# Audio tower on one core: the softmax exponent one step later, transposes of P two steps behind, K's cast behind the band's copy, reciprocals of the sums spread as fp16 halves

## The edit

- `TURN = 2`: TensorE transposes unit u at step u+2 (before: u+1), ScalarE copies it there. ScalarE's exponent of unit u moves from step u to step u+1. The steps that follow a pair move by one with it: reciprocals, products with v and spreading, the copy of the spread sums, the last product. `STEPS` becomes 29 (28).
- `NP = 4`: four buffers for P and `nmax` (two). VectorE's minimum of unit s waits for the transposes of unit s-4, and no longer for an exponent.
- ScalarE's cast of K moves from its own slot to the next one, behind that slot's q, v and band copies; VectorE's low half of K moves from one slot after to two.
- The reciprocals are split into two fp16 parts, scaled by `CS` = 2048: one reciprocal, one scaling into the high part, one operation for the low part (linked), and `spread_sums` makes two fp16 matmuls, accumulated, against an fp16 identity where it made one fp32 matmul. The copy of the sums divides by `CS`. ScalarE makes the fp16 identity once in the setup.
- The planner's numbers: `STEP_US` 2.6 (2.9), slots of the paired plan 9 and 14 (7 and 12).
- To make room in memory, the base of the slots is kept once and broadcast over the three token groups.

```diff
-STEPS = UNITS + 4
+TURN = 2
+NP = 4
+STEPS = UNITS + TURN + 3
...
-    return 0.45 * (s < UNITS and s % 2 == 0) + 0.32 * (1 <= s <= UNITS) + 2.5 * (pair_at(s, 2) is not None)
+    return 0.45 * (s < UNITS and s % 2 == 0) + 0.32 * (TURN <= s < UNITS + TURN) + 2.5 * (pair_at(s, TURN + 1) is not None)
...
-STEP_US, CONV_US = 2.9, 0.077
-weight_of = [24, 4, 4] + [7 if use else 12 for use in PROJ] + [max(2, (STEP_US - step_load(s)) / CONV_US) for s in range(STEPS)]
+STEP_US, CONV_US = 2.6, 0.077
+weight_of = [24, 4, 4] + [9 if use else 14 for use in PROJ] + [max(2, (STEP_US - step_load(s)) / CONV_US) for s in range(STEPS)]
...
             def spread_sums(w, g):
                 for j in range(J):
-                    for r in range(2):
-                        last = mm(w[r * DH:(r + 1) * DH, j * A:(j + 1) * A],
-                                  prec[:, 2 * g + r, j:j + 1].to_broadcast((A, DH)), ident[0:A, 0:A])
+                    for x in range(2):
+                        for r in range(2):
+                            last = mm(w[r * DH:(r + 1) * DH, j * A:(j + 1) * A],
+                                      prec_hl[:, x, 2 * g + r, j:j + 1].to_broadcast((A, DH)), ident_h[:, :],
+                                      start=(x == 0), stop=(x == 1))
...
-                    if ro.a is not None and 1 <= s <= UNITS:
-                        pe.wait_ge(p_ready.h, p_ready.at(ro.a, s))
-                        step(ro, ("T", s - 1), lambda w: turn_p(w, s - 1))
+                    if ro.a is not None and TURN <= s < UNITS + TURN:
+                        u = s - TURN
+                        pe.wait_ge(p_ready.h, p_ready.at(ro.a, u + 1))
+                        step(ro, ("T", u), lambda w: turn_p(w, u))
...
-                    if ro.a is not None and name == "k":
-                        act.wait_ge(k_summed.h, k_summed.at(ro.a, n + 1))
-                        act.activation(K[:, 0, n, :], th[:, n % 2, :], ACT.Copy).then_inc(k_hi_ready.h, 1)
                     if ro.a is not None and name == "v":
...
                     if ro.tm is not None and r in MIX_AT:
                         tok_band(ro.tm, MIX_AT[r])
+                    name, n = PROJ[r - 1] or (None, 0)
+                    if ro.a is not None and r > 0 and name == "k":
+                        act.wait_ge(k_summed.h, k_summed.at(ro.a, n + 1))
+                        act.activation(K[:, 0, n, :], th[:, n % 2, :], ACT.Copy).then_inc(k_hi_ready.h, 1)
...
-                    if ro.a is not None and s < UNITS:
-                        h, j = unit(s)
-                        act.wait_ge(nmax_ready.h, nmax_ready.at(ro.a, s + 1))
-                        act.activation(Pm[:, s % 2, :], Pm[:, s % 2, :], ACT.Exp, bias=nmax[:, s % 2:s % 2 + 1],
-                                       scale=-1.0, accum_out=psums[:, h, j:j + 1]).then_inc(p_ready.h, 1)
                     if ro.a is not None and 1 <= s <= UNITS:
                         u = s - 1
+                        (h, j), n = unit(u), u % NP
+                        act.wait_ge(nmax_ready.h, nmax_ready.at(ro.a, u + 1))
+                        act.activation(Pm[:, n, :], Pm[:, n, :], ACT.Exp, bias=nmax[:, n:n + 1],
+                                       scale=-1.0, accum_out=psums[:, h, j:j + 1]).then_inc(p_ready.h, 1)
+                    if ro.a is not None and TURN <= s < UNITS + TURN:
+                        u = s - TURN
                         bank = wait_full(act, ro, ("T", u))
...
-                        if s >= 2:
-
-                            dve.wait_ge(p_ready.h, p_ready.at(ro.a, s - 1))
-                            wait_full(dve, ro, ("T", s - 2))
-                        dve.tensor_tensor_reduce(Pm[:, s % 2, :], bank[0:A, 0:TOK], offset_of[:, unit(s)[0], :], -SCORE, 3e38,
-                                                 ALU.add, ALU.min, nmax[:, s % 2:s % 2 + 1]).then_inc(nmax_ready.h, 1)
-                    g = pair_at(s, 1)
+                        if s >= NP:
+
+                            wait_full(dve, ro, ("T", s - NP))
+                        n = s % NP
+                        dve.tensor_tensor_reduce(Pm[:, n, :], bank[0:A, 0:TOK], offset_of[:, unit(s)[0], :], -SCORE, 3e38,
+                                                 ALU.add, ALU.min, nmax[:, n:n + 1]).then_inc(nmax_ready.h, 1)
+                    g = pair_at(s, TURN)
                     if ro.a is not None and g is not None:
-                        dve.wait_ge(p_ready.h, p_ready.at(ro.a, s))
-                        dve.reciprocal(prec[:, 2 * g:2 * g + 2, :], psums[:, 2 * g:2 * g + 2, :])\
-                            .then_inc(prec_ready.h, 1)
+                        dve.wait_ge(p_ready.h, p_ready.at(ro.a, (g + 1) * PAIR_UNITS))
+                        pair = slice(2 * g, 2 * g + 2)
+                        main.link(dve.reciprocal(prec[:, pair, :], psums[:, pair, :]))
+                        main.link(dve.tensor_scalar(prec_hl[:, 0, pair, :], prec[:, pair, :], CS, None, ALU.mult))
+                        dve.scalar_tensor_tensor(prec_hl[:, 1, pair, :], prec[:, pair, :], CS, prec_hl[:, 0, pair, :],
+                                                 ALU.mult, ALU.subtract).then_inc(prec_ready.h, 1)
```

More of the change, by code:

```diff
@@ L245, in w_uses @@
             out += [(("S", s), t), (("S", s + 1), t)]
-        if attends and 1 <= s <= UNITS:
-            out.append((("T", s - 1), t + 0.7))
+        if attends and TURN <= s < UNITS + TURN:
+            out.append((("T", s - TURN), t + 0.7))
         if mixes and s in order.hid:
             out += [(u, t + 1.2) for u in hid_uses(order.hid[s])]
-        if attends and pair_at(s, 2) is not None:
-            out += [((name, pair_at(s, 2)), t + 2.5) for name in "ON"]
+        if attends and pair_at(s, TURN + 1) is not None:
+            out += [((name, pair_at(s, TURN + 1)), t + 2.5) for name in "ON"]
         if mixes and s in order.down:
@@ L404, in build @@
         gate1_b = sb("gate1_b", [A, E1])
-        slot_base = sb("slot_base", [A, J, E1])
+        slot_base = sb("slot_base", [A, E1])
         tokens = sb("tokens", [A, J])
@@ L476, in build @@
         f_p = area_k[:, KT * 512:KT * 640].rearrange("p (k n) -> p k n", k=KT)
-        nmax = sb("nmax", [A, 2])
+        nmax = sb("nmax", [A, NP])
         psums = sb("psums", [A, H0, J])
         prec = sb("prec", [A, H0, J])
-        area_h = sb("area_h", [128, 8 * TOK + 4 * TOK])
+        prec_hl = sb("prec_hl", [A, 2, H0, J], F16)
+        ident_h = sb("ident_h", [A, A], F16)
+        area_h = sb("area_h", [128, 8 * TOK + 2 * TOK + NP * TOK])
         hid = area_h[:, 0:4 * TOK].rearrange("p (j n) -> p j n", j=4)
@@ L1195, in turn_p @@
                 for i in range(J):
-                    last = pe.transpose(w[0:A, i * A:(i + 1) * A], Pm[:, u % 2, i * A:(i + 1) * A], ident[0:A, 0:A])
+                    last = pe.transpose(w[0:A, i * A:(i + 1) * A], Pm[:, u % NP, i * A:(i + 1) * A], ident[0:A, 0:A])
                 return last
@@ L1321, in iteration @@
                     conv_at(ro, STEP0 + s)
-                    if ro.a is not None and pair_at(s, 2) is not None:
-                        attend_pair(ro, pair_at(s, 2))
+                    if ro.a is not None and pair_at(s, TURN + 1) is not None:
+                        attend_pair(ro, pair_at(s, TURN + 1))
                     if ro.f is not None and s in ro.order.down:
@@ L1373, in _ @@
             pe.wait_ge(s_off, H0)
+            pe.wait_ge(s_ident, 1)
             every_batch(pe, iteration)
@@ L1539, in iteration @@
                             act.wait_ge(o_ready.h, o_ready.at(ro.a, g))
[L1540 to L1545 removed]
+                        act.activation(sums_b[:, :], bank[:, 0:TOK], ACT.Copy, scale=1 / CS).then_inc(sums_spread.h, 1)
                     if ro.a is not None and 1 <= s <= UNITS:
                         u = s - 1
+                        (h, j), n = unit(u), u % NP
[4 more added lines that the diff above has]
+                        u = s - TURN
                         bank = wait_full(act, ro, ("T", u))
@@ L1929, in late @@
                     link(dve.scalar_tensor_tensor(mr[:, :, :], pos[:, :, :], float(CAP), sel[:, :, :], ALU.is_lt, ALU.mult))
-                    link(dve.tensor_tensor(pos[:, :, :], slot_base[:, :, :], pos[:, :, :], ALU.subtract))
+                    link(dve.tensor_tensor(pos[:, :, :], slot_base[:, :].unsqueeze(1).to_broadcast((A, J, E1)), pos[:, :, :],
+                                           ALU.subtract))
                     link(dve.tensor_tensor(pos[:, :, :], pos[:, :, :], mr[:, :, :], ALU.mult))
@@ L2035, in iteration @@
                                                  ALU.add, ALU.subtract).then_inc(q_ready.h, 1)
-                    if ro.a is not None and r > 0 and name == "k":
+                    name, n = PROJ[r - 2] or (None, 0)
+                    if ro.a is not None and r > 1 and name == "k":
                         dve.wait_ge(k_hi_ready.h, k_hi_ready.at(ro.a, n + 1))
@@ L2279, in pack @@
```

(2 more changed lines are left out.)

9 lines of the change are left out of this document (5 added, 4 removed).

## The program it belongs to

```
h = tok(x)      # dynamic 31-tap convolution per head (softmax over the taps), a 31-tap
                # convolution 128 -> 512 without padding (375 -> 345 tokens), selu, 512 -> 128
h = h + attention0(layernorm(h))   # 8 heads of 64: softmax over (q+u).k + (q+v).pos, times v, w_out
h = h + mixture0(layernorm(h))     # 8 experts of 256, the best two by softmax, and a shared expert
h = h + attention1(layernorm(h))   # linear, no softmax, over groups of three tokens
h = h + experts1(layernorm(h))     # 64 experts of 64, eight chosen from four of eight groups,
                                   # at most 256 tokens an expert, gathered and scattered
return h                           # 16 x 345 x 128
```

## Where the time went without the edit

| | us |
|---|---|
| median of 3 runs (2270.18 to 2274.98) | 2274.12 |
| the profiled execution's own time | 2273.06 |
| its span, first to last instruction | 2270.9 |
| TensorE matmul busy | 1872.3 (82%) |
| VectorE busy | 1471.5 (65%) |
| ScalarE busy | 877.0 (39%) |
| GpSimd busy | 744.2 (33%) |

### Profiler output for the unedited kernel

The page is one execution under the profiler, slowest core; times in us unless marked ns, Lnnn a source line. Parts: engine busy times, 40 slices in busy tenths (PEclk is TensorE's granted clock), DMA queues, the critical chain, the costliest instruction groups (busy, mean ns, idle before and its releaser), DMA issues. The chain is left out here.

```text
span 2270.9 us, 47537 instructions
## 1 busy us (share of the span) xinstructions
PE 1872.3 (82%) x17168; PEld 1503.8 (66%) x17168; DVE 1471.5 (65%) x4835; ACT 877.0 (39%) x2196; POOL 744.2 (33%) x630
## 2 busy tenths in 40 slices
PE   3687999999899999999999999999988786166660
PEld 2576777877777777778777877787765555144440
DVE  4784365777677767776777677777677777344440
ACT  2353444534353435453545353534344341021120
POOL 1000000005051414232332323232325326768885
PEclk9999999999999999999999999999998998577775
DMA  6763844534243334333342334132300001067665
GB/s 213 268 256 105 282 157 146 168 105 139 84 140 120 111 97 121 120 111 96 112 122 81 110 90 128 59 119 85 109 2 10 7 3 26 8 120 121 114 92 73
DMA packets 167575, 251.56 MB, mean 111 GB/s; under 512 B 67363, under 2 KB 122995, under 8 KB 166592
## 3 DMA queue, kind: packets, MB, share of 16 engines
q10 hardware_dynamic: 43656, 153.58, 20.9%
q0 software_dynamic: 56688, 51.20, 10.6%
q1 hardware_dynamic: 67016, 43.91, 7.4%
HBM read 203.09 MB, written 87.40 MB: 128 GB/s over the span
## 5 line engine op out<-in xcount | busy, mean ns | idle before, releaser
L1023 PE MATMUL Cb<-seq_hi,ring 128*128 128x174 f16 x4356 | 575.2, 240 | 20.5 <-DVE seq_lo L1733 10.4
L1023 PE MATMUL Cb<-seq_lo,ring 128*128 128x174 f16 x2178 | 507.6, 240 | 0.0
L939 POOL DMA_INDIRECT slots_dram<-rows,slot_i x384 | 457.5, 1191 | 121.2 <-issue 121.2
L1023 PEld LDWEIGHTS Cb<-seq_hi,ring 128*128 128x128 f16 x4356 | 388.8, 98 | 52.2 <-DVE seq_lo L1733 11.1
L1544 ACT ACTIVATE area_h<-area_h,nmax 115x345 f32<-115x345 f32 x384 | 223.3, 581 | 489.0 <-DVE nmax L2059 488.8
L927 POOL TENSOR_TENSOR rstd<-ve,minus_half 115x3 f32<-115x3 f32 x64 | 59.0, 922 | 1068.5 <-DVE ve L1801 538.9
L2059 DVE CUSTOM_DVE_ANT_0 area_h<-W,offsets 115x345 f32<-115x345 f32 x384 | 196.6, 513 | 133.9 <-PE W L1023 128.7
L1023 PE MATMUL W<-area_k,qv 64*115 64x345 f16 (+1 forms) x1920 | 255.8, 384 | 8.4 <-ACT area_k L1550 6.1
L1969 DVE SCALAR_TENSOR_TENSOR area_h<-area_h,W 128x345 f32<-128x345 f32 x256 | 131.4, 514 | 147.5 <-ACT area_h L1510 113.0
L1023 PEld LDWEIGHTS Cb<-seq_lo,ring 128*128 128x128 f16 x2178 | 213.1, 98 | 14.4
L1196 PE MATMUL W<-ident,area_h 115*115 115x115 f32 x1152 | 194.5, 278 | 33.4 <-ACT area_h L1544 21.4
(11 more groups left out here) (265 smaller groups left out, 2952.7 us busy)
## 6 DMA issues: line engine op xcount, KB each, us to landing
ring<-filters_dram ACTq DMA_DIRECT2D x252, 512.0 KB, 3.4
slots_dram<-in_empty_slots POOLq DMA_DIRECT2D x8, 1544.0 KB, 14.2
area_k<-slots_dram SPq DMA_DIRECT2D x64, 193.0 KB
filters_dram<-ring ACTq DMA_DIRECT2D x24, 512.0 KB, 4.4
band<-band_dram SPq DMA_DIRECT2D x64, 189.0 KB, 3.3
filters_dram<-offsets ACTq DMA_DIRECT2D x12, 512.0 KB, 4.2
slots_dram<-rows,slot_i POOLq DMA_INDIRECT x384
x_win<-in_xpad SPq DMA_DIRECT2D x16, 252.0 KB
```

Source lines behind the costliest of these rows:

```text
L939: pool.indirect_dma_start(out=slots_d, out_offset=bass.IndirectOffsetOnAxis(ap=slot_i[parity(b)][:, m:m + 1], axis=0), in_=rows[parity(b)] ...
L1023: return pe.matmul(o, l, r, start=start, stop=stop)
```

## Forecast, written ahead of the run

TensorE's own stream plus its waits were taken to bound the fourteen convolution batches, the tail carried over. Gains 21 + 19 + 3 + 12 + 5 = 60 us off 2273.1 gave 2213, forecast 2214 us; range 2176 to 2264.

## On the chip

Faster: a run takes 2.8% less time than it did.

The changed kernel takes 2208.59 us (median of 4, 2205.36 to 2209.94), the one before on the same chip 2272.22 (median of 4): a ratio of 0.9717, 95% interval [0.9700, 0.9734], 63.6 us less. The forecast was 2214.

The account below looks back on a forecast made before the run.

Parts of the forecast that it names:

- The 0.16 us that I added to each wait: Added to each TensorE wait, since a convolution matmul is recorded 0.24 us long while the next starts 0.08 behind it.
- (a): K's cast behind the band's copy, with more filler: TensorE's wait for that copy shrinks; 21 us, bounds 8 and 29.
- (b): Exponent one step later, four P buffers, transposes two behind: fewer TensorE waits over fourteen batches; 19 us, bounds -66 and 58.
- (e): Two batches without convolution: shorter waits from the later exponent and transposes; 5 us, bounds 0 and 20.
- (c): The logits' wait for the last y copy shortens by 0.7 us each; 3 us, bounds 0 and 9.
- (d): Reciprocals as two fp16 halves: TensorE's burst goes from 0.69 to 0.50 us, 64 bursts; 12 us, bounds -4 and 25.
- (f): Two more VectorE operations a pair, 2 us a batch, hidden while VectorE has room; without it 32 us.
- rival 1: (b) and (e) are spent on new hand-overs; gain 36 us, 2238, with low ends of (a) and (d) 2262; chance 0.22.
- Rival 2: Every wait of (a) to (c) goes, and 12 + 10 of (d) and (e): 118 us, 2156; chance 0.13.
- rival 3: New bank table: TensorE waits for score banks that VectorE frees in the same step; slower, 2304; chance 0.10.
- Rival 4: The band's copy still waits, on VectorE, and fp16 bursts run singly: 2243, within rival 1's span; no own chance.

Follow-up runs that it names:

- three further edits: Changed kernel with VectorE's minimum 23 taken in step 22, next-pair sequence casts and subtractions split in halves, logits' product later in step 0: 2181.85 us, the fastest.

## Afterwards

### Why the prediction was right, step by step

- **What bounds it** held: leaving out the two with exponent or transposes moved alone, TensorE is busy 1389 to 1396 us in the first part with fp16 bursts, 1407 and 1411 with fp32, and the rest of the lengths' differences is standing. Batches are 103.1 and 109.3 us, for 103 and 111. The 0.16 us that I added to each wait is not seen: with K's cast put back the listed waits grow by 20.5 us and the first part by 19.4. Here the listed waits are the price as they stand.
- **(a) 21 us**: the right cause. Band to product is 1.18 us for 1.22 worked out; the wait went from 25.0 to 2.9 us; put back it costs 18.1 singly and 25.7 under the old order and weights. That 22.1 us of wait went where 29 less 7 were forecast is luck in part: the 4 us of the added 0.16s aren't there, and 4 us of the 7 that should stay did not stay. The weights, which I had as part of it, move 3.8 us of band wait and take 5.0 from the logits: nothing net.
- **(b) 19 and (e) 5**: 17.2 together when put back singly, 26.1 under the old weights; of these lengths the first part has 8.7 and 19.3 us. ScalarE's wait moved as said, from the minimum to the transposes. Of the two hand-overs a batch forecast, that of unit 21 behind score 23 came, at 1.0 us rather than 0.7, and that of hidden product 7 hardly. Of the two stalls behind the casts and the selu in odd batches only that of unit 17 came. The forecast took 58.5 us and left 39; the rows have 46.8 and leave 26.0, with 7.1 in two classes (hidden and selu units) that had 1.8 before. So 15.5 us of waits went for the 19 forecast; start and rest were both put too high. (e) was low: 8.2 us for 5.
- **(c) 3**: 1.4 us (8.7 to 7.3). It hangs on the slot of the filler's selu group, and a change of steps or weights can take it away or bring it.
- **(d) 12**: 8.6 put back singly, 12.5 when it comes alone. The burst shrank by 0.28 us (I had 0.19), 16 us in 56 bursts of the first part; putting back shows 12.5 of it there, less 4.9 in the two batches without convolution, which go together with a clock that fell less often there, by a cause that is open. By the rule of the Trainium skill that the prediction weighed ("TensorE: Matmul & The Clock Gate", section "LDWEIGHTS (loading the stationary operand)") twelve loads of 64 columns take 0.64 us, an estimate; from its first record to the next product the burst takes 0.41 us. The trace does not agree.
- **(f) hidden**: standing is the same with and without VectorE's operations (53.4 and 53.1). They are 0.34 us a pair by their records, for 0.5 forecast, and VectorE is busy 1.1 us more a batch than with fp32 bursts (1074.8 and 1059.2 us in fourteen), for 2.
- **Rivals**: rival 1 (the steps give nothing back) falls with the 17.2 us of the order; its low end should read 2267 and not 2262, since the terms it counts then give 8 + 3 - 4 = 7 us. Rival 2 (every wait goes) did not come with this change; three further edits, not part of it, brought 2182. Of the bank table (rival 3) one use a batch showed, where five would have eaten the gain. Rival 4 falls with the band's 2.9 us and the burst's 0.41.
- **Where it was off**: the measured time lies 5.4 us below the forecast, 3.6 of it gain (63.6 for 60) and the rest the kernel before, which took 2272.2 us here for the 2274.1 that I started from. The terms priced the waits of the kernel before, each class once, and from that end they come near: put in one after the other, bursts with buffers, K's cast, order and weights are worth 12.5, 25.7, 26.1 and -0.7 us, where (d) was 12, (a) 21, (b) and (e) 24 and (c) 3. Taken back singly from the other end they don't: K's cast, the order and the weights are worth 34.6 us so, and 51.1 together. The prediction said nothing of that.

### What to carry to other kernels

Price a change by the waits it takes off the engine that bounds the stretch, and take the waits as the profile lists them; but expect parts that move the same filler or the same queue not to add, and put back more than one at a time before calling a part worthless: the weights gave nothing singly and 8.2 us under the old order. When a consumer is moved a step later to free a queue, move what consumes its result too: either half alone was 24 and 63 us slower than neither here, both together 17 faster. After a gain, read the waits again: three stalls with a fixed place in the batch were worth another 27 us.

### What the hardware showed

Behind some of TensorE's longest waits the granted clock fell to half, 1.2 of 2.4 GHz, for 3.4 us. In the changed kernel one such stretch begins right behind a wait of 1.48 us that ended at 984.84; below it stands the batch that holds it:

```profile
985.00:988.40 3.40, 3.40 (x16) 2.90 (x17) 2.65 (x10) 3.37 (x8) 0.00 (x0) 0.50 0.00 0
...
907.70:1017.00 109.30, 104.06 (x1022) 85.94 (x1020) 84.34 (x292) 50.93 (x128) 34.04 (x29) 0.98 0.35 104
```

Not every such wait has one behind it: the same wait of unit 17, 1.47 or 1.48 us long in six odd batches, was followed by a stretch in two. Besides the one that runs over from the setup, the first part had 6 such stretches before, 4 after the change (one at its very end) and none in the fastest kernel. With the transposes one step behind, whose waits at these are up to 3.5 us long, half speed lasted 54.6 us of the first part, and TensorE's busy time was 1410.0 us for 1394.0.

What a stretch costs differs. In the kernel before an odd batch takes 112.1 us without one (939.3 to 1051.4), 113.4 with one (1158.7 to 1272.1) and 115.0 with two, so there part of a wait's price is paid after it. In the changed kernel the batch above has 1.3 us more of TensorE's records than the odd batch of the first section (104.06 and 102.76) and the same length, 109.3 us: it only stands less.
